# Graph layer with a mixture of experts: logits ahead of the second half product, ranks ahead of the expert layers, and two scatters moved to the tail

### What does this kernel compute?

```python
xn = layernorm(x)
agg = segment_sum(edge_weight[:, None] * (xn @ w_nbr)[src], dst)
x = x + agg + xn @ w_own + bias

z = layernorm(x)
top_p, top_idx = top_k(softmax(z @ Wr + br), 2)
weights = top_p / top_p.sum(-1)
zn = layernorm(z)                                  # again, inside the experts
h = gelu((zn * ln_g[e] + ln_b[e]) @ W1[e] + b1[e])  # for each expert e
y = h @ W2[e] + b2[e]
out = x + sum over the two chosen e of weights * y[e]
```

### Which lines change?

It does four things. TensorE: in all steps the logits of block i - 1 come ahead of the second half of group 2i, and the ranks right behind it. VectorE: from step 5 on, routing comes ahead of the addition of group 2i, and the choice of the next two tiles comes behind the places of block i - 1 and ahead of the outputs of tile a - 1 (in the early steps also ahead of the one-hots). ScalarE: from step 5 on, the normalised rows and the share come ahead of the scaling of tile a. GpSimd: the scatters of tiles 35 and 37 leave the loop and come in the tail, in the order 39, 35, 40, 41, 37; their outputs are held in the first two blocks' columns of `xs`, and each tile has an index column of its own.

```diff
+    LATE = [FIRST - 7, FIRST - 5]
+    TAIL = [FIRST - 3, LATE[0], FIRST - 2, FIRST - 1, LATE[1]]
+    ADDS = [a for a in range(FIRST - 3) if a not in LATE] + TAIL + list(range(FIRST, MT))
+    def added(a):
+        return ADDS.index(a) + 1
...
+        def outputs_of(a):
+            if a in LATE:
+                return xs[:, LATE.index(a) * D:(LATE.index(a) + 1) * D]
+            return y[:, a % NY * D:(a % NY + 1) * D]
...
             def add_rows(a):
                 pool.wait_ge(m_y, a + 1)
-                if a:
-                    pool.wait_ge(m_sum, 16 * a)
+                if added(a) > 1:
+                    pool.wait_ge(m_sum, 16 * (added(a) - 1))
...
-                if a:
+                if a and a - 1 not in LATE:
                     add_rows(a - 1)
...
-            add_rows(FIRST - 3)
+            for a in TAIL[0:2]:
+                add_rows(a)
             to_buckets(NT - 2)
-            add_rows(FIRST - 2)
-            add_rows(FIRST - 1)
+            for a in TAIL[2:]:
+                add_rows(a)
             to_buckets(NT - 1)
...
             def rows_back(a):
                 dve.wait_ge(m_o, a + 1)
-                if a >= NY:
-                    dve.wait_ge(m_sum, 16 * (a - NY + 1))
+                if a in LATE:
+                    dve.wait_ge(x1_out, 16 * (LATE.index(a) + 1))
+                elif a >= NY and a - NY not in LATE:
+                    dve.wait_ge(m_sum, 16 * added(a - NY))
...
                     zn_scale_of(i - 1, 2 * i + 2)
+                    route(i - 1, 2 * i + 3)
                     add_group(2 * i)
-                    route(i - 1, 2 * i + 3)
-                if a and not soon:
-                    rows_back(a - 1)
                 if i >= 1:
                     places(i - 1)
-                if a and soon:
+                    na, nb = tiles_of(i + 1)
+                    if na is not None:
+                        next_tile(na)
+                        next_tile(nb)
+                if a:
                     rows_back(a - 1)
                 if soon:
                     add_group(2 * i)
                     for g in range(2 * i + 2 if i else 3, 2 * i + 4):
                         for k in range(CG):
                             one_hot(g, k)
-                if i >= 1:
-                    na, nb = tiles_of(i + 1)
-                    if na is not None:
-                        next_tile(na)
-                        next_tile(nb)
                 add_group(2 * i + 1)
...
-                if a is not None:
-                    scaled(a)
-                if i >= SOON:
+                elif i >= SOON:
                     zn_of(i - 1)
                     share(i - 1)
                 if a is not None:
+                    scaled(a)
                     gelu(a)
...
                 group(2 * i, range(CG // 2))
                 if i >= 1:
                     z_transpose(i - 1)
-                if 1 <= i < SOON:
+                if i >= 1:
                     logits(i - 1)
-                    group(2 * i, range(CG // 2, CG))
-                else:
-                    group(2 * i, range(CG // 2, CG))
-                    if i >= 1:
-                        logits(i - 1)
-                if 1 <= i < SOON:
+                group(2 * i, range(CG // 2, CG))
+                if i >= 1:
                     ranks(i - 1)
                 if a is not None:
                     rows_t(a)
                 if a:
                     layer2(a - 1)
-                if i >= SOON:
-                    ranks(i - 1)
                 if a is not None:
                     layer1(a)
```

More of the change, by code:

```diff
@@ L139, in gnn_moe @@
         xe, xe_t = sb("xe", NX * ROW), sb("xe_t", 2 * KD * P)
-        y, y_idx = sb("y", NY * D), sb("y_idx", NY, I32)
+        y, y_idx = sb("y", NY * D), sb("y_idx", MT, I32)
         ps_agg = bank("ps_agg", 2)
@@ L372, in add_rows @@
                     pool.wait_ge(trash_out, 16)
-                k = a % NY
                 pool.indirect_dma_start(
-                    out=out, out_offset=bass.IndirectOffsetOnAxis(ap=y_idx[:, k:k + 1], axis=0),
-                    in_=y[:, k * D:(k + 1) * D], in_offset=None, compute_op=ALU.add).then_inc(m_sum, 16)
+                    out=out, out_offset=bass.IndirectOffsetOnAxis(ap=y_idx[:, a:a + 1], axis=0),
+                    in_=outputs_of(a), in_offset=None, compute_op=ALU.add).then_inc(m_sum, 16)
             for i in range(NT - 1):
@@ L396, in _ @@
             gathers(NG - 1, slice(CG // 2, CG))
-            add_rows(FIRST - 3)
+            for a in TAIL[0:2]:
+                add_rows(a)
             to_buckets(NT - 2)
-            add_rows(FIRST - 2)
-            add_rows(FIRST - 1)
+            for a in TAIL[2:]:
+                add_rows(a)
             to_buckets(NT - 1)
-            for a in range(FIRST, SURE):
+            for a in ADDS[ADDS.index(FIRST):SURE]:
                 add_rows(a)
@@ L410, in adds_from @@
                         adds_from(a + 1)
-                    pool.wait_ge(m_sum, 16 * a + 16)
+                    pool.wait_ge(m_sum, 16 * added(a))
                     pool.sem_inc(carried, 1)
@@ L738, in rows_back @@
             def rows_back(a):
-                k, w = a % NY, a % NW
-                at, back = y[:, k * D:(k + 1) * D], xe[:, a % NX * ROW:(a % NX + 1) * ROW]
+                w = a % NW
+                at, back = outputs_of(a), xe[:, a % NX * ROW:(a % NX + 1) * ROW]
                 dve.wait_ge(m_o, a + 1)
-                if a >= NY:
-                    dve.wait_ge(m_sum, 16 * (a - NY + 1))
+                if a in LATE:
+                    dve.wait_ge(x1_out, 16 * (LATE.index(a) + 1))
+                elif a >= NY and a - NY not in LATE:
+                    dve.wait_ge(m_sum, 16 * added(a - NY))
                 dve.tensor_tensor(at, ps_o[:, 0, 0:D], wx[:, w * WX + AT_B2:(w + 1) * WX], ALU.add).then_inc(m_yb, 1)
-                dve.tensor_copy(y_idx[:, k:k + 1], back[:, D:D + 1])
+                dve.tensor_copy(y_idx[:, a:a + 1], back[:, D:D + 1])
                 dve.wait_ge(m_yb, a + 1)
```

### What does the profiler show before the change?

The page is one execution under the profiler, slowest core; times in us unless marked ns, Lnnn a source line. Parts: engine busy times, 40 slices in busy tenths (PEclk is TensorE's granted clock), DMA queues, the critical chain, the costliest instruction groups (busy, mean ns, idle before and its releaser), DMA issues. The chain is left out here.

```text
span 763.4 us, 15899 instructions
## 1 busy us (share of the span) xinstructions
PE 673.9 (88%) x4820; PEld 636.2 (83%) x4820; DVE 467.9 (61%) x2552; ACT 250.4 (33%) x756; POOL 520.1 (68%) x524
## 2 busy tenths in 40 slices
PE   0474699999999989999998999999899999999993
PEld 0473698899999989898897989989888998899993
DVE  7988756755685557557555754855665475776100
ACT  3841123233333232323223232322323233344341
POOL 7677777777777777777777777777777775322211
PEclk9998889999999999999999999999999999999997
DMA  9899865776667666756766675676667566576641
GB/s 290 292 339 324 305 216 141 226 243 199 205 183 245 204 176 210 242 166 179 245 205 175 210 241 163 182 246 203 182 205 241 162 179 222 142 214 212 179 146 17
DMA packets 59080, 159.47 MB, mean 209 GB/s; under 512 B 10928, under 2 KB 36784, under 8 KB 50928
## 3 DMA queue, kind: packets, MB, share of 16 engines
q1 hardware_dynamic: 29856, 93.17, 35.6%
q0 software_dynamic: 29136, 65.23, 31.9%
HBM read 136.80 MB, written 21.56 MB: 207 GB/s over the span
## 5 line engine op out<-in xcount | busy, mean ns | idle before, releaser
L318 POOL DMA_INDIRECT G<-tab,idx x368 | 354.7, 964 | 114.0 <-issue 110.6
L883 ACT ACTIVATE hid_t<-ps_h,wx 128x128 f32<-128x128 f32 x440 | 125.8, 368 | 341.6 <-PE ps_h L1061 341.6
L996 PE MATMUL ps_agg<-S,G 128*128 128x128 f32 x1568 | 200.2, 286 | 32.3 <-DMA G<-tab,idx 28.7
L996 PEld LDWEIGHTS ps_agg<-S,G 128*128 128x128 f32 x1568 | 191.4, 201 | 37.3 <-DMA G<-tab,idx 33.3
L1061 PE MATMUL ps_h<-xe_t,wx 128*128 128x128 f32 x1760 | 209.7, 278 | 3.0 <-ACT xe_t L871 3.0
L1061 PEld LDWEIGHTS ps_h<-xe_t,wx 128*128 128x128 f32 x1760 | 206.0, 194 | 5.2 <-issue 3.5
L1077 PE MATMUL ps_o<-w_sb,hid_t 128*128 x880 | 199.4, 380 | 0.8 <-issue 0.8
L1077 PEld LDWEIGHTS ps_o<-w_sb,hid_t 128*128 128x128 f32 x880 | 163.2, 190 | 21.4 <-issue 1.5
L374 POOL DMA_INDIRECT out<-y,y_idx x55 | 88.7, 1612 | 82.7 <-DVE y L747 66.3
L512 DVE TENSOR_SCALAR S<-iota_f,rel,wgt_sb 128x128 f32<-128x128 f32 x392 | 124.5, 358 | 0.0
L744 DVE TENSOR_TENSOR y<-ps_o,wx 128x256 f32<-128x256 f32 x55 | 23.4, 425 | 133.3 <-PE ps_o L1077 133.3
(11 more groups left out here) (118 smaller groups left out, 572.3 us busy)
## 6 DMA issues: line engine op xcount, KB each, us to landing
wx<-W1x SPq DMA_DIRECT2D x55, 1158.0 KB, 6.4
w_sb<-W SPq DMA_DIRECT2D x8, 1024.0 KB, 16.4
xe<-buckets SPq DMA_DIRECT2D x55, 129.0 KB
G<-tab,idx POOLq DMA_INDIRECT x368
xs<-x SPq DMA_DIRECT2D x5, 640.0 KB, 10.0
tab<-wx SPq DMA_DIRECT2D x5, 640.0 KB, 7.6
out<-xs SPq DMA_DIRECT2D x25, 128.0 KB
buckets<-pad SPq DMA_DIRECT2D x8, 129.0 KB, 17.5
```

The costliest lines, as they stand in the source:

```text
L318: pool.indirect_dma_start(out=to, out_offset=None, in_=rows, in_offset=bass.IndirectOffsetOnAxis(ap=at, axis=0)).then_inc(done, 16)
L883: act.activation(hid_t[:, (k * KH + j) * P:(k * KH + j + 1) * P], ps_h[:, j // 4, j % 4 * P:(j % 4 + 1) * P], ACT.Gelu, bias=wx[:, w * WX ...
L996: last = pe.matmul(ps_agg[:, g % 2, d * P:(d + 1) * P], G[:, s * D + d * P:s * D + (d + 1) * P], S[:, s * P:(s + 1) * P], start=(k == 0 an ...
```

### How fast was the old version?

| | before |
|---|---|
| median of 3 runs | 767.51 us |
| the profiled execution's own time | 765.21 us |
| its span | 763.4 us |
| TensorE matmuls busy | 673.9 us (88%) |
| VectorE busy | 467.9 us (61%) |
| ScalarE busy | 250.4 us (33%) |
| GpSimd busy | 520.1 us (68%) |
| mean granted TensorE clock | 0.975 |

### What happened to the run time?

Change in run time: +7.1%.

| | before | after |
|---|---|---|
| median | 767.38 us (4 runs, 763.56 to 768.68) | 820.49 us (4 runs, 819.91 to 823.47) |
| ratio to before | | 1.0709, 95% interval 1.0662 to 1.0755 |
| span of the profiled execution | 763.4 us | 818.1 us |
| TensorE matmuls busy | 673.9 us | 700.6 us |
| mean granted TensorE clock | 0.975 | 0.955 |

A forecast was written before the change was run, and what follows sets the result against it. GpSimd's gathers set 26.68 us a step before; TensorE, at 27.7 us, was to become the limit. Over 19 steps that added 24 us, the earlier first tile saved 2: 767.5 + 24 - 2 = 790 us, range 777 to 804.

The forecast's parts named there:

- TensorE would go idle ahead of the ranks for about 2.4 us a step: Behind the second half product, the rank matmuls wait for routing's last sum: about 2.4 us a step with the handover.
- the logits, ahead of the second half product, would wait 0.47 us for the copy of z: Before the logits, TensorE waits for the transposed z's copy: 0.47 us in early steps, taken as 0.6 with cold restart.
- 24.65 + 0.6 + 2.4 = 27.7 us: Main-loop step: TensorE's work alone 24.65 us, wait before the logits 0.6, idle time before the ranks 2.4.
- GpSimd would cease to be the limit: In the main loop, a 27.7 us step exceeds GpSimd's 26.68 us for issuing gathers, so gathers stop being the limit.
- the two scatters taken out of the loop: Moved to the tail, they relieve GpSimd, no longer the limit: gain nothing; in the tail they fit its idle time.
- the earlier choice of tiles: Choosing tiles ahead of the one-hots should start the first expert tile up to 3 us earlier; the sum took 2.

### Why was the prediction right in direction and too low by 30 us?

The forecast was 790 us with a range of 777 to 804; the kernel took 820.49 us, 53.1 us more than before. The main cause is the place of the rank matmuls: from step 5 of the main loop on they stand right behind the second half product and wait 2.30 us in each of 18 steps (0.90 us in the last one) for VectorE's routing, which expert work had covered before; and in 11 of the 18 TensorE's clock falls behind that wait. With the ranks alone put back behind the second expert layer the kernel took 764.08 us (0.9944 of before, 0.9917 to 0.9972).

- The forecast said that TensorE would go idle ahead of the ranks for about 2.4 us a step, because routing's first one-hot reuses the slots of the group that is just ending and so can't run ahead. It was 2.30 us in each of 18 steps. In the last step of the loop, whose routing has no one-hots, it was 0.90 us, and with the one-hots taken out of routing 0.7 to 1.1 us in the 18 steps, 776.06 us in all. This step of the argument held, though the wait for the slots was the smaller part: 0.65 us, while the one-hots' own time inside routing was 0.9. The forecast gave the last step of the loop the same price as the others, 27.7 us; it took 25.5.
- It took from the early steps that the logits, ahead of the second half product, would wait 0.47 us for the copy of z, and put 0.6 for it, restart included. The wait was 0.47 us in each of the 18 steps; the logits' new place cost 0.74 in all, as the next point has it.
- It put a step at 24.65 + 0.6 + 2.4 = 27.7 us. At full clock it was 28.32 us: 24.65, and 0.74 for the logits' place, 2.54 from the end of issue of the second half product to the ranks, and 0.4 for the small matmuls behind it (ranks 0.47 instead of 0.37 us, from the transposition of the tile's rows to the second layer 0.55 instead of 0.26). The terms were too small by 0.6 us, about 11 us in 18 steps.
- It said that GpSimd would cease to be the limit. It did: none of the 18 steps waits for a gather, so the two scatters taken out of the loop can bring nothing there (that is argued from the waits; they were not tried alone). In the tail they cost nothing that shows either: from the last transposition of z to the end of the span it is 107.1 us (711.0 to 818.1) instead of 105.4 (657.96 to 763.4), and the 1.7 us between them are one second layer at half clock.
- Its sum for a step has no term for a fall of TensorE's clock; this is the step of the argument that failed, and the largest miss. In 11 of the 18 steps the granted clock fell behind the idle time from full speed to the lower level, 1.2 GHz, and the second layer took 5.40 us (once 5.22) instead of 3.72. The 11 steps together are 18.5 us longer than at 28.32 us each. With 11 matmuls of no use in the idle time, and so with the ranks starting as late as in the changed kernel, no step of the traced execution was slow, each took 28.3 to 28.5 us, and the kernel 804.43 us (1.0495 of before instead of 1.0709). Why 7 of the 18 steps escaped stays open. The profile before had the sign: after waits for gathers of 2.13, 1.90 and 1.87 us the 16 matmuls of a half product took 3.68, 3.13 and 3.67 us instead of 2.05, though after waits of 1.89, 2.50 and 3.36 us they did not:

```profile
270.82 3.68 PE L996 MATMUL ps_agg<-S,G 128*128 128x128 f32 x16 [2.13 <-DMA G<-tab,idx]
...
405.80 2.05 PE L996 MATMUL ps_agg<-S,G 128*128 128x128 f32 x16 [3.36 <-DMA G<-tab,idx]
```

- The Trainium skill's page "TensorE: Matmul & The Clock Gate", section "HAM oscillation — how this bites in real kernels", describes a matmul loop that waits in each round and is gated down again in each, so that the price is paid as often as the loop runs. The traces agree in part: the clock fell in 11 of 18 steps at an idle time of 2.30 us, in 18 of 18 with the ranks moved alone in the kernel before (2.8 us idle), and in none of 18 at 0.7 to 1.1 us.
- It credited the earlier choice of tiles with up to 3 us at the first expert tile, and the sum took 2 of them. There was nothing: the first tile's scaling on ScalarE stands behind the normalised rows, which wait for VectorE, and both started within 0.12 us of where they had. ScalarE in the kernel before:

```profile
93.10 1.09 ACT L854 ACTIVATE zrow<-z,nmr,root 128x256 f32<-128x256 f32 x2 [3.40 <-DVE nmr L649]
94.09 0.78 ACT L871 ACTIVATE xe_t<-ps_t,wx 128x128 f32<-128x128 f32 x2
```

and in the kernel after:

```profile
93.21 1.09 ACT L866 ACTIVATE zrow<-z,nmr,root 128x256 f32<-128x256 f32 x2 [3.39 <-DVE nmr L662]
94.21 0.79 ACT L883 ACTIVATE xe_t<-ps_t,wx 128x128 f32<-128x128 f32 x2
```

The sum, then: 33.7 us from steps of 28.32 us instead of 26.45 on average (18 times) and 18.5 us from the clock are 52.2 of the 54.7 us between the two profiled spans. The rest is, in the main, 1.0 us in the last step of the loop and 1.7 in the tail. The medians lie 53.1 us apart.

The other parts of the change together (logits, the order on VectorE and ScalarE, the scatters) make the kernel about half a per cent faster, as the kernel with the ranks put back shows. Which of them brings it was not tried.

### What carries over to other kernels?

Before moving an instruction of the busiest engine ahead of work that covers a wait, write down for its producer the earliest moment at which it can end, ring slots included: here a one-hot for a coming group, woven into routing to fill VectorE's gaps, tied routing to TensorE's own last product. Then add the clock to the price of every recurring wait of TensorE: an idle time of 2.3 us in a step of 28 us cost another 1.0 us a step on average. Work placed in the gap tells the two prices apart, and work of the same engine that is of use should stand there.

### What did the runs show of the hardware that was not expected?

- The idle time's length alone doesn't decide whether the clock falls. Before the change, an idle time of 3.36 us that began 402 us into the run was followed by a half product at full speed (2.05 us), others of 1.87, 1.90 and 2.13 us by slow ones (3.13 to 3.68 us); after it, 2.30 us each time gave 11 slow steps and 7 fast ones, and the slow steps lasted 1.7 us longer. With the ranks moved alone in the kernel before, 2.8 us idle, all 18 were slow, and 16 of them lost more each: the second layer took about 6.1 us. With the ranks put back, a half product took 3.42 us behind waits of only 0.47 and 0.80 us.
- A matmul written with 128 fp32 columns shows up as two matmuls in the trace: 22 of them were x44 and 5.08 us, 11 were x22 and 2.62 us, 0.22 us for each as issued.
- From the ranks to the second layer it took 1.02 us behind idle time, 0.99 us where 11 matmuls filled it and 0.61 us where 22 did (455.88 to 456.49) and the sum had been ready for 2.5 us. So the 0.4 us aren't the price of idle time; they came where the ranks started just as the sum was ready. What makes them was not tried.
